# Weighing one step later: order of TensorE's work, clip size, sum buffers and weight-piece steps in an attention stage

### Which function is being tuned?

```python
scores = jnp.einsum('bhqd,bhkd->bhqk', Q, K)
scores = jnp.clip(scores, -80.0, 80.0)
scores = jnp.where(causal, scores, -jnp.inf)
weights = jax.nn.softmax(scores / jnp.sqrt(jnp.float32(d_qk)), axis=-1)
attn = jnp.einsum('bhqk,bhkd->bhqd', weights, V)
...
wq = fp4_quant_dequant(w)      # blocks of 16: scale by max/6, round to the FP4 grid, scale back
```

### Which lines change?

TensorE's list in the attention stage becomes scores of k+1, then weights of k-1 (it was k). One clip instruction covers four heads where one covered two, and waits for both exponentials. `added` gets a buffer per sum. ScalarE copies `ps_o` out between the two exponentials of a step (it was after them), of step 5 for the first half and of step 1 of the next group for the second. VectorE's steps on the weight piece are spread over the twelve steps of the group, one per step (they were bunched at steps 2, 3, 8 and 9). Exponentials of steps 0 and 1 of the next group wait for the sum that reads their buffer.

```diff
-        added = sb("added", [P, NI, BANK])
+        added = sb("added", [P, len(SUMS), NI, BANK])
...
                 for pair in range(2):
                     act.wait_ge(sc_ready, number * 2 + (pair + 1))
                     act.activation(probs[:, k % PROBS, 2 * pair:2 * pair + 2, off:BANK], ...
+                    if pair == 0 and between is not None:
+                        copy_out(*between)
...
+                    if k == 0 and not first:
+                        between = (*preceding(it2, s), 1)
+                    if k == 4:
+                        between = (it2, s, 0)
...
-                    if k == 3:
-                        copy_out(it2, s, 0)
-                    if k == NS - 1:
-                        copy_out(it2, s, 1)
...
-            def clip(it2, s, k, pair):
+            def clip(it2, s, k):
...
-                dve.wait_ge(sc_free, number * 2 + (pair + 1 + RING2))
+                dve.wait_ge(sc_free, number * 2 + (2 + RING2))
...
-                    pr = probs[:, k % PROBS, heads, off_rest:BANK]
+                    pr = probs[:, k % PROBS, :, off_rest:BANK]
...
-                dve.wait_ge(pv_done, step_no(it2, s, SUMS[n - 1][1] + SUM_LAG - (0 if n else NS)) + PROBS + 1)
+                dve.wait_ge(pv_done, step_no(it2, s, b + SUM_LAG - NS) + PROBS + 1)
...
             def body(it2, s, first, last):
                 for k in range(NS):
...
                         score(*following(it2, s), 0)
-                    weigh(it2, s, k)
+                    if k > 0:
+                        weigh(it2, s, k - 1)
+                    elif not first:
+                        weigh(*preceding(it2, s), NS - 1)
```

More of the change, by code:

```diff
@@ L603, in following, with preceding @@
             return (it2, 1) if s == 0 else (it2 + 1, 0)
+        def preceding(it2, s):
+            return (it2, 0) if s == 1 else (it2 - 1, 1)
         def step_no(it2, s, k):
@@ L689, in _, with exponentials @@
                 act.sem_inc(w_stored[h], 16)
-            def exponentials(it2, s, k):
+            def exponentials(it2, s, k, first, between=None):
                 number = step_no(it2, s, k)
@@ L699, in exponentials @@
                         act.wait_ge(summed, sums(it2, s, n + 1))
+                    if k - PROBS + NS in x and not first:
+                        act.wait_ge(summed, sums(*preceding(it2, s), n + 1))
                 for pair in range(2):
@@ L710, in copy_out @@
                 act.copy(o_sb[:, half, :], ps_o[:]).then_inc(o_free, 1)
-            exponentials(0, 0, 0)
+            exponentials(0, 0, 0, True)
             def body(it2, s, first, last):
                 for k in range(NS):
+                    between = None
+                    if k == 0 and not first:
+                        between = (*preceding(it2, s), 1)
+                    if k == 4:
+                        between = (it2, s, 0)
                     if k + 1 < NS:
-                        exponentials(it2, s, k + 1)
+                        exponentials(it2, s, k + 1, first, between)
                     elif not last:
-                        exponentials(*following(it2, s), 0)
+                        exponentials(*following(it2, s), 0, False)
                     if k == 6:
@@ L722, in body @@
                         act.mul(w_big[:], w_sb[:, s, :], MAGIC).then_inc(w_magic, 1)
-                    if k == 3:
-                        copy_out(it2, s, 0)
-                    if k == NS - 1:
-                        copy_out(it2, s, 1)
             groups(act, body)
+            copy_out(G2 - 1, 1, 1)
         @block.vector
@@ L733, in _ @@
             dve.wait_ge(s_cst, 3)
-            def clip(it2, s, k, pair):
+            def clip(it2, s, k):
                 number = step_no(it2, s, k)
                 half, j, off = STEPS[k]
-                heads = slice(2 * pair, 2 * pair + 2)
-                dve.wait_ge(sc_free, number * 2 + (pair + 1 + RING2))
+                dve.wait_ge(sc_free, number * 2 + (2 + RING2))
                 if j >= 4 * half:
-                    pr = probs[:, k % PROBS, heads, off:off + P]
+                    pr = probs[:, k % PROBS, :, off:off + P]
                     i = dve.scalar_tensor_tensor(out=pr, in0=pr, scalar=P_MIN,
-                                                 in1=bound[:].unsqueeze(1).to_broadcast([P, 2, P]),
+                                                 in1=bound[:].unsqueeze(1).to_broadcast([P, NI, P]),
                                                  op0=ALU.max, op1=ALU.min)
@@ L757, in add_up @@
                 a, b = SUMS[n]
-                own(dve, clipped, step_no(it2, s, b) * 2 + 2)
-                dve.wait_ge(pv_done, step_no(it2, s, SUMS[n - 1][1] + SUM_LAG - (0 if n else NS)) + PROBS + 1)
+                own(dve, clipped, step_no(it2, s, b) + 1)
+                dve.wait_ge(pv_done, step_no(it2, s, b + SUM_LAG - NS) + PROBS + 1)
                 heads = slice(2 * pair, 2 * pair + 2)
-                dve.tensor_tensor(added[:, heads], probs[:, a % PROBS, heads], probs[:, b % PROBS, heads],
+                dve.tensor_tensor(added[:, n, heads], probs[:, a % PROBS, heads], probs[:, b % PROBS, heads],
                                   ALU.add).then_inc(summed, 1)
@@ L784, in normalise @@
                 dve.tensor_tensor(o, o, d_sb[:], ALU.mult).then_inc(normed, 1)
-            clip(0, 0, 0, 0)
-            clip(0, 0, 0, 1)
+            clip(0, 0, 0)
             def body(it2, s, first, last):
-                before = (it2, 0) if s == 1 else (it2 - 1, 1)
+                before = preceding(it2, s)
                 piece = it2 * 2 + s
+                scaled = piece * SCALES_STEPS
+                rounded = piece * ROUND_STEPS
                 w_all = w_sb[:, s, :]
                 w = blocks_of(w_all)
+                w_bits = w_big[:].bitcast(I32)
@@ L794, in body @@
                 for k in range(NS):
[L795 to L800, removed]
-                        if not first:
[L802 to L820, removed]
@@ new lines, in body @@
+                    if k + 1 < NS:
+                        clip(it2, s, k + 1)
+                    elif not last:
+                        clip(*following(it2, s), 0)
+                    if k == 0:
+                        if not first:
+                            invert(*before, 1)
+                        dve.wait_ge(w_loaded[s], it2 * 16 + 16)
+                        dve.tensor_reduce(w_amax[:], w, AX_X, ALU.max, apply_absolute_value=True).then_inc(w_scaled, 1)
+                    elif k == 1:
+                        if not first:
+                            turn_back(*before, 1)
+                        own(dve, w_scaled, scaled + 1)
+                        dve.tensor_scalar(w_scale[:], w_amax[:], SIXTH * MAGIC, MIN_SCALE * MAGIC, ALU.mult,
+                                          ALU.max).then_inc(w_scaled, 1)
+                    elif k == 2:
+                        if not first:
+                            normalise(*before, 1)
+                        own(dve, w_scaled, scaled + 2)
+                        dve.reciprocal(w_inv[:], w_scale[:]).then_inc(w_scaled, 1)
+                    elif k == 3:
+                        turn(it2, s, 0)
+                        own(dve, w_scaled, scaled + 3)
+                        dve.tensor_scalar(w_inv[:], w_inv[:], TIES, None, ALU.mult).then_inc(w_scaled, 1)
+                    elif k == 4:
+                        invert(it2, s, 0)
+                        own(dve, w_scaled, scaled + 4)
+                        dve.tensor_tensor(w, w, spread(w_inv[:], WP // QB), ALU.mult).then_inc(w_y, 1)
+                    elif k == 5:
+                        turn_back(it2, s, 0)
+                        add_up(it2, s, 0, 0)
+                    elif k == 6:
+                        normalise(it2, s, 0)
+                        add_up(it2, s, 0, 1)
+                    elif k == 7:
+                        if len(SUMS) > 1:
@@ L821, in body @@
                             add_up(it2, s, 1, 0)
-                        elif at == (8, 1):
+                    elif k == 8:
+                        if len(SUMS) > 1:
                             add_up(it2, s, 1, 1)
[L824 to L832, removed]
-                        dve.wait_ge(w_magic, piece + 1)
-                        fp4_round(dve, w_all, w_big[:], w_tmp[:], w_rounded, piece * ROUND_STEPS)
-                    if k == 9:
-                        own(dve, w_rounded, piece * ROUND_STEPS + ROUND_STEPS)
+                        dve.wait_ge(w_magic, piece + 1)
@@ new lines, in body @@
+                        dve.tensor_scalar(w_bits, w_bits, EXPONENT, TOP_MANTISSA, ALU.bitwise_and,
+                                          ALU.bitwise_or).then_inc(w_rounded, 1)
+                    elif k == 9:
+                        own(dve, w_rounded, rounded + 1)
+                        dve.scalar_tensor_tensor(out=w_tmp[:], in0=w_big[:], scalar=1.5, in1=w_all, op0=ALU.max,
```

(18 more changed lines are left out.)

### What does the profiler show before the change?

The page is one execution under the profiler, slowest core; times in us unless marked ns, Lnnn a source line. Parts: engine busy times, 40 slices in busy tenths (PEclk is TensorE's granted clock), DMA queues, the critical chain, the costliest instruction groups (busy, mean ns, idle before and its releaser), DMA issues.

```text
span 3290.7 us, 66416 instructions
## 1 busy us (share of the span) xinstructions
PE 3064.7 (93%) x23492; PEld 2228.5 (68%) x23492; DVE 2676.2 (81%) x5004; ACT 1223.3 (37%) x1830; POOL 659.1 (20%) x633
## 2 busy tenths in 40 slices
PE   7999588888888988886999999999999999999999
PEld 6777434444444444444788888888888888888887
DVE  6777378888888888886888888888888888888886
ACT  3444255555555656563222222222222222222221
POOL 2433200000000000000322333333232322322222
PEclk9999899999999999997999999999999999999999
DMA  6999955565656555544000000000000000000000
GB/s 235 338 334 338 294 147 167 143 170 141 172 144 170 150 164 156 155 112 151 26 30 29 29 29 29 29 29 29 29 29 29 29 32 29 30 33 29 29 23 13
DMA packets 234507, 351.37 MB, mean 107 GB/s; under 512 B 17616, under 2 KB 117840, under 8 KB 234448
## 3 DMA queue, kind: packets, MB, share of 16 engines
q1 hardware_dynamic: 234448, 350.59, 34.6%
HBM read 205.55 MB, written 144.97 MB: 107 GB/s over the span
## 4 chain that ended last, share of the span: by engine, by line
PE 52%; DVE 1%; ACT 0%; POOL 0%; issue 0%; DVEq 0%
PE p_ring L1419 29%; PE p_ring L1447 15%; PE p_ring L1405 5%; PE p_ring L1437 2%; PE p_ring L1427 1%; DVE sb_fp_tmp L102 0%; DVE sb_xq L1320 0%; DVE sb_xq L104 0%; DVE sb_h_amax L88 0%; DVE sb_h L1331 0%; DVE sb_ht_lo L1349 0%; DVE sb_stats L1295 0%; DVE sb_xq L1312 0%; DVE sb_x L1293 0%; DVE sb_h L104 0%
## 5 line engine op out<-in xcount | busy, mean ns | idle before, releaser
L702 ACT ACTIVATE sb_probs<-scores 128x1024 f32<-128x1024 f32 (+3 forms) x768 | 582.4, 812 | 485.8 <-PE scores L863 482.3
L1419 PE MATMUL p_ring<-sb_wg_hi,sb_xq_hi 128*128 128x512 f32 (+1 forms) x1536 | 457.6, 379 | 0.0
L1419 PE MATMUL p_ring<-sb_wg_lo,sb_xq_hi 128*128 128x512 f32 (+1 forms) x1536 | 448.1, 373 | 0.0
L1419 PE MATMUL p_ring<-sb_wg_hi,sb_xq_lo 128*128 128x512 f32 (+1 forms) x1536 | 447.5, 372 | 0.0
L878 PE MATMUL ps_o<-sb_probs,sb_v 128*32 128x512 f32 (+3 forms) x3072 | 328.2, 499 | 77.1 <-DVE sb_probs L752 76.0
L752 DVE TENSOR_SCALAR sb_probs<-sb_probs 128x1024 f32<-128x1024 f32 (+3 forms) x640 | 333.8, 526 | 61.4 <-ACT sb_probs L702 61.4
L744 DVE SCALAR_TENSOR_TENSOR sb_probs<-sb_probs,sb_bound 128x256 f32<-128x256 f32 x512 | 207.9, 417 | 157.9 <-ACT sb_probs L702 152.2
L1182 POOL TENSOR_TENSOR sb_h<-sb_h,sb_h_inv 128x512 f32<-128x512 f32 (+1 forms) x192 | 210.8, 1098 | 543.0 <-DVE sb_h_inv L94 543.0
L1419 PEld LDWEIGHTS p_ring<-sb_wg_hi,sb_xq_lo 128*128 128x128 f32 x1536 | 285.6, 188 | 41.7
L1419 PEld LDWEIGHTS p_ring<-sb_wg_lo,sb_xq_hi 128*128 128x128 f32 x1536 | 285.0, 188 | 41.2
L1419 PEld LDWEIGHTS p_ring<-sb_wg_hi,sb_xq_hi 128*128 128x128 f32 x1536 | 277.3, 189 | 35.9
(11 more groups left out here) (139 smaller groups left out, 5951.0 us busy)
## 6 DMA issues: line engine op xcount, KB each, us to landing
kq<-sb_kq_out SPq DMA_DIRECT2D x64, 1024.0 KB, 8.6
sb_xin<-in_L_attn_x_dram SPq DMA_DIRECT2D x32, 512.0 KB, 5.8
rq<-sb_r_out SPq DMA_DIRECT2D x32, 512.0 KB, 6.9
v<-sb_v_out SPq DMA_DIRECT2D x64, 256.0 KB, 6.0
sb_k_hi<-kq SPq DMA_DIRECT2D x32, 512.0 KB
sb_q_hi<-kq SPq DMA_DIRECT2D x32, 512.0 KB
sb_k_lo<-kq SPq DMA_DIRECT2D x32, 512.0 KB
sb_q_lo<-kq SPq DMA_DIRECT2D x32, 512.0 KB
```

The lines of the kernel that those rows point to most:

```text
L702: act.activation(probs[:, k % PROBS, 2 * pair:2 * pair + 2, off:BANK], scores[(2 * k + pair) % RING2][:, :, off:BANK], ACT.Exp, scale=SCAL ...
L1419: i = pe.matmul(ps[:, m, 0:b0 - a0], xt[a][:, c, :], wg[b][:, m, c, a0:b0], start=(c == 0 and a == b == 0), stop=(c == DC - 1 and a == 1))
```

### How long did it take before?

| what | value |
| --- | --- |
| time, median of 3 | 3290.67 us (3288.65 to 3292.39) |
| profiled execution: time, span | 3292.51 us, 3290.7 us |
| TensorE matmul (PE) busy | 3064.7 us, 93% |
| VectorE (DVE) busy | 2676.2 us, 81% |
| ScalarE (ACT) busy | 1223.3 us, 37% |
| L702 exponentials | x768, 582.4 us |
| L752 clips, plain | x640, 333.8 us, mean 526 ns |
| L744 clips with the mask | x512, 207.9 us, mean 417 ns |
| mean granted TensorE clock | 0.987 |

### What was predicted before the run?

TensorE was taken to bound attention, though not fully (222 of 250 us busy). 3.3 us gained less about 1.6 us given back made 1.7 us per group, times 32 groups 54 us: 3236 us, 3212 to 3264 us 8 times in 10.

### What happened to the run time?

New time over old: 0.9751, so faster.

The kernel after the change takes 3208.56 us (median; 3207.72 to 3209.62, 4 runs) where the kernel before took 3290.53 us in the same comparison (4 runs): a ratio of 0.9751, 95% interval 0.9734 to 0.9768, so 82 us or 2.5% faster. The profiled execution has a span of 3207.7 us against 3290.7 us.

What follows compares the result with a forecast made beforehand.

Steps and rivals of the forecast that it cites:

- waits taken away: TensorE's waits in attention for clips, the ps_o copy and sums nearly all go, drain overlaps again: 3.3 us per group gained.
- dearer wait for the first exponential: Scores of k+1 wait for the first exponential of k: about 1.9 us per group, of which 1.0 us is paid already.
- wait for VectorE at the sums: Weighing of the sums at steps 7 and 9 may still wait some 0.7 us per group for VectorE.
- the floor: Three score buffers keep a full attention step from being shorter than about 2.54 us; bare TensorE work some 2.36 us.
- The strongest way to the other side: VectorE falls behind at steps 5 to 9, 0.6 us more per group than TensorE gains: about 3310 us; slower: 0.06.

### Why was the prediction right in direction and too small?

The forecast was 3236 us (3212 to 3264) from 3290.7 us; 3208.56 us was measured. The direction was right, the gain was 82 us in place of 54 us, and the time lies 3 us below the range.

**The main cause of the outcome.** Before, TensorE weighed step k right behind the scores of k+1 and waited there for VectorE's clips (69.8 us in attention, 520 to 1520 us) and, in the two steps that use them, for the sums. Weighing k-1 instead gives each of these a whole step of slack, but only if the copies of `ps_o` move behind the first exponential of steps 5 and 1. The two together, with nothing of VectorE's part, took 3207.29 us, the whole gain. The order alone took 3287.02 us against 3291.1 us before: the copies then held the exponentials, and TensorE stood idle for 1.71 us behind them. The copies alone took 3377.26 us, and VectorE's part without either 3383.56 us. So neither half pays by itself; the effects don't add up.

**The account of a group.** Here are the windows view (stretch, its length, busy us of PE, PEld, DVE, ACT and POOL, clock, DMA) and TensorE's waits (total us, times, longest us) over the 30 regular groups, all but the first and the last, before and then after:

```profile
451.50:1456.80 1005.30, 894.86 (x12486) 414.50 (x12482) 837.35 (x1711) 586.72 (x810) 0.00 (x0) 1.00 0.57 157
PE ps_o L878 <- DVE sb_probs L752: 72.2, 152, 0.8
PE scores L863 <- ACT sb_probs L702: 32.4, 60, 0.6
```

```profile
450.92:1374.04 923.12, 878.71 (x12484) 420.78 (x12480) 767.83 (x1171) 586.98 (x810) 0.00 (x0) 1.00 0.63 171
PE scores L886 <- ACT sb_probs L708: 28.1, 70, 0.6
```

TensorE was idle for 3.7 us of each group and is now idle for 1.5 us; its busy time fell from 29.8 to 29.3 us. The forecast was a sum of three terms, and the traces give the size of each:

| term, us per group | forecast | measured |
| --- | --- | --- |
| waits taken away | -3.3 | -3.1 |
| dearer wait for the first exponential | +0.9 | +0.4 |
| wait for VectorE at the sums | +0.7 | 0 |
| together | -1.7 | -2.7 |

**Waits taken away: right.** The forecast said that with one step of slack nearly all of the waiting for clips, copy and sums goes. The clips were 2.4 us per group and are gone. The sums had cost about 0.55 us: steps 8 and 10 took 3.47 and 3.39 us where scores and weighing alone come to 3.22 us (1.36 and 1.86) and 3.08 us (0.80 and 2.28), read where nothing delays them. Most of the difference the profile had counted as busy. The copy, though, had cost nothing. The profile's row for it (48.8 us) is one of weight loads. In the timeline before, the copy (L710) ends 0.4 to 0.6 us ahead of the weighing and the second clip 0.13 us ahead of it, so the clip was what TensorE waited for:

```profile
700.19 0.59 ACT L710 COPY sb_o<-ps_o 128x512 f32<-128x512 f32 x1
700.34 0.69 DVE L752 TENSOR_SCALAR sb_probs<-sb_probs 128x1024 f32<-128x1024 f32 x1 [0.22 <-ACT sb_probs L702]
701.17 0.64 PE L878 MATMUL ps_o<-sb_probs,sb_v 128*32 128x512 f32 x4 [0.29 <-DVE sb_probs L752]
```

**The step that failed: a wait of 0.7 us per group for VectorE at the sums of steps 7 and 9.** It isn't there. After the change each sum ends 0.33 to 0.40 us before the first product that reads it (0.05 us before, when it was the last thing waited for). The two steps in which the sums are weighed (scores 9 to 10, and 11 to 0 of the next group) take 2.94 and 2.99 us, and that is what TensorE's own work adds up to (scores 1.09 and weighing 1.86; scores 0.70 and weighing about 2.3). Even the kernel with small clips, one sum buffer and VectorE 89% busy has 2.95 and 2.99 us there. The forecast gave VectorE's load a price, but with a step of slack it had none: 0.7 us times 32 groups are 22 us, most of the 27 us missed.

**A smaller miss: what the floor costs.** The forecast said that a full step can't be shorter than 2.54 us, since the scores of k+1 need the first exponential of k. That was right: the six full steps (scores of 512 queries) now take 2.55 or 2.56 us. But it took TensorE's bare work in such a step for 2.36 us, and the profile after counts 2.43 to 2.45 us busy in five of the six. So the idle time ahead of scores grew from 1.1 to 1.5 us per group and not to 1.9 us, another 0.5 us per group. Together the two misses are more than the 27 us, since 0.2 us less than forecast was taken away and the work behind attention took 1.8 us longer.

**A test of the floor.** Leaving out 1.4 us of denominator matmuls per group, which stood in four of the steps at the floor, took TensorE's busy time from 238.5 to 228 us of 250 and left the time at 3206.31 us. The Trainium skill, Perfetto Trace Analysis, § Optimization Strategy, reads the same gap repeated through a stretch as a possible sign of too few buffers in SBUF or PSUM; the repeated wait for exponentials behind three score buffers agrees with it, though no run here had a fourth.

**The strongest way to the other side.** The forecast feared that the merged clip, starting only after the second exponential, would hold TensorE. Without the order and the moved copies that happens: 3383.56 us, with TensorE idle for clips for 3.7 us per group in place of 2.4 us. About 23 of the 92 us lost are the clock, which fell to 0.5 for 14 stretches of attention, and TensorE also waits 0.95 us per group at the sums. With the order none of these waits is there.

**What the clips of four heads bring.** VectorE is busy for 741 us of 900 us where it is busy for 797 us with clips of two heads and bunched weight-piece steps. The Trainium skill, Perfetto Trace Analysis, § Optimizing Scalar/DVE Operations, says that grouping into larger operations helps when the engine is saturated, and that splitting them may help when it is not and holds up others. The runs agree: 1225 ns for 2048 elements a row replace two of 685 ns, nothing is gained since VectorE wasn't the limit, and without the order the kernel with the larger clips, which TensorE waits for, is slower than before. What the spreading of the weight-piece steps does by itself was not tried.

### What carries over to other kernels?

When an engine's list is shifted to give its inputs a step of slack, look for everything that waits for the shifted work and stands ahead of the next input on another engine: here a 0.58 us copy on an engine busy 59% of the time held back 80 us of 84. Then work out each step from its longest loop (scores, exponential, scores) and from the engine's own work, take the larger, and add no price for an engine that is merely busy: 89% with a step of slack cost nothing. A large busy share of TensorE isn't a limit either; 10 us of 250 could be taken out of it, from steps that the loop sets, without moving the end. And where an engine waits for several things, look which one ended last: the row that names the copy named one that had been done for 0.4 to 0.6 us.

### What did the runs show of the hardware?

I had not expected the clock to answer to waits as short as these. In the kernel with the copies alone a wait of 1.37 us was followed by 3.4 us at a granted clock of 0.53, the level of 1.2 GHz, and the weighings there took 1.93 and 1.74 us for 1.06 and 1.04 us. Over 250 us its granted clock was 0.96 to 0.98, and its mean group was 0.9 us longer than the sum of its median steps; in the kernels of 3207 us both are within 0.1 us. That is about 28 us over 32 groups of what this kernel lost. The kernel with the order alone (waits of 1.71 us) and the one with VectorE's part alone (waits of 1.4 us) have such stretches at a clock of 0.5 too, 6 and 14 of them in attention, at a price of about 9 and 23 us. The kernel before and the kernel after have none there, and in their regular groups TensorE's longest waits for clips or exponentials are 0.8 and 0.6 us. The Trainium skill, TensorE: Matmul & The Clock Gate, § HAM oscillation — how this bites in real kernels, tells of a clock that falls when TensorE idles between bursts and of bursts that then start slow; the slow weighing behind the wait agrees, while another wait of 1.37 us in the same trace, with a weighing of 1.06 us behind it, shows that the wait's length alone doesn't decide it.
